# One transformer layer over 4096 tokens: order of work in four places changed

## The diff under test

- Step 3: four ups run ahead of the contexts and four behind them (before: one and four, and three behind `attn_out`); in step 15 the eighth up moves ahead of `attn_out`. ScalarE's order in step 3 follows.
- Even steps on VectorE: `parts(n, 3)` and `normalise1(s + 3)` move from between `softmax_top` and `turn_probs` to behind it, `parts(n, 5)` and `parts(n, 6)` each move one place back, and the cast of part 3 goes to ScalarE except in the last block.
- Gathers and the prefills before them run five and six chunks ahead instead of six and seven.
- TensorE runs 4, 4 and 9 unused products before the contexts of steps 0, 1 and 2.
- Behind the loop: TensorE turns the last chunk's normalised rows, in the place of the transposing DMA; `parts` of the last-but-one block are put in another order; the last four stores alternate between two queues.

```diff
@@ helpers @@
+        def turn2(c):
+            return 2 if c == NC - 1 else c
+        def bank_turned2(c):
+            return BANK_K if c == NC - 1 else BANK_FF
...
         def cast_on_dve(m):
-            return 2 if m == LAST - 1 else ON_ACT
+            return 2 if m == LAST - 1 else ON_ACT if m == LAST else ON_ACT - 1
@@ sync @@
-                if live(s + 7):
-                    prefill(s + 7)
+                if s >= 1 and live(s + 6):
+                    prefill(s + 6)
...
-            n2_turned(NC - 1)
             for p in range(2):
                 store(LAST - 1, p)
-            for t in range(BT):
+            for t in range(0, BT, 2):
                 sp.wait_ge(y_ready, 2 * LAST + t + 1)
@@ gpsimd @@
             deviation1(6)
-            gather(8)
             add_output_bias(5)
...
-                if live(s + 6):
-                    gather(s + 6)
+                if live(s + 5):
+                    gather(s + 5)
@@ vector, for s in range(3, NC), behind softmax_top(s) @@
                 elif n is not None:
-                    parts(n, 3)
                     normalise2(s - 1)
-                    if live(s + 3):
-                        normalise1(s + 3)
                 else:
                     normalise2(s - 1)
                 turn_probs(s)
...
                 elif n is not None:
+                    parts(n, 3)
                     parts(n, 4)
-                    parts(n, 5)
                 else:
                     if live(s + 3):
                         normalise1(s + 3)
                 scale_context(s)
                 turn_context(s)
                 if n is not None:
-                    parts(n, 6)
+                    parts(n, 5)
...
                 low_context(s)
                 if s == 3:
...
                     low_part2(s - 1)
-                    statistics1(s + 4)
                 elif n is not None:
+                    parts(n, 6)
+                    low_part2(s - 1)
                     parts(n, 7)
-                    low_part2(s - 1)
                     if live(s + 4):
                         statistics1(s + 4)
+                    if live(s + 3):
+                        normalise1(s + 3)
                 else:
...
                     parts(m, 0)
-                    low_part2(s - 1)
+                    if s < NC - 1:
+                        low_part2(s - 1)
                     parts(m, 1)
                     if s == NC - 1:
                         parts(m, 2)
+                        parts(m, 3)
+                        low_part2(s - 1)
                 residual(s)
                 statistics2(s)
                 aggregate2(s)
                 if s == 3:
+                    statistics1(s + 4)
                     parts(m, 1)
...
-            parts(LAST - 1, 3)
             parts(LAST - 1, 4)
             normalise2(NC - 1)
             parts(LAST - 1, 5)
-            low_part2(NC - 1)
             parts(LAST - 1, 6)
+            low_turned2(NC - 1)
             parts(LAST - 1, 7)
@@ scalar @@
-                    for f in range(ON_ACT, FB):
+                    for f in range(cast_on_dve(n), FB):
                         high_part(n, f)
...
                     exponentials(s)
-                    if live(s + 1):
+                    if live(s + 1) and s > 3:
                         keys(s + 1, 0)
                         values(s + 1)
                     gelu(m, 0)
...
                     gelu(m, 1)
-                    if s == NC - 1:
+                    if s == 3:
+                        values(s + 1)
+                    if s in (3, NC - 1):
                         gelu(m, 2)
                         gelu(m, 3)
                     high_context(s)
+                    if s == 3:
+                        keys(s + 1, 0)
...
-            high_part2(NC - 1)
+            high_turned2(NC - 1)
             high_part(LAST - 1, FB - 1)
...
+            for t in range(1, BT, 2):
+                act_e.wait_ge(y_ready, 2 * LAST + t + 1)
+                act_e.dma_start(out_v[2 * LAST + t // T, :, t % T, :], y[:, t // T, t % T, :])\
+                    .then_inc(y_stored[t // T], 16)
@@ tensor @@
                 if f == 0:
-                    if m >= 1:
+                    if m == LAST:
+                        pe.wait_ge(n2t_lo, 3)
+                        pe.wait_ge(n2_landed, 32 * (2 * m - 1))
+                    elif m >= 1:
                         pe.wait_ge(n2_landed, 32 * 2 * m)
...
+                    idle((4, 4, 9)[s], BANK_UP)
                     contexts(s)
                     values(s + 1)
                 elif m is not None:
...
-                    ahead = (1, 5) if live(s + 1) else (4, 7)
+                    ahead = (4, 8) if s in (3, NC - 1) else (1, 5)
                     for f in range(ahead[0]):
                         up(m, f)
                     contexts(s)
...
             down_part(LAST - 1, range(BT), range(0, 4))
-            down_part(LAST - 1, range(BT), range(4, FB))
+            down_part(LAST - 1, range(BT), range(4, 5))
+            turn_second(NC - 1)
+            down_part(LAST - 1, range(BT), range(5, FB))
             for f in range(FB):
                 up(LAST, f)
```

More of the change, by code:

```diff
@@ L216, in cast_on_dve @@
         def cast_on_dve(m):
-            return 2 if m == LAST - 1 else ON_ACT
+            return 2 if m == LAST - 1 else ON_ACT if m == LAST else ON_ACT - 1
         def casts_ahead(m):
             return sum(cast_on_dve(i) for i in range(m))
+        out_v = out.rearrange("(c t p) e -> c p t e", t=T, p=P)
         block = ctx.enter_context(nc.Block())
@@ L272, in values_placed @@
                                  v_sb[rows32, c % 2].rearrange("p t h x -> p t (h x)")).then_inc(vx_landed[c % 2], 16)
-            out_v = out.rearrange("(c t p) e -> c p t e", t=T, p=P)
             def store(m, p):
@@ L492, in low_turned2 @@
             def low_turned2(c):
-                dve.wait_ge(n2t_hi, c + 1)
+                dve.wait_ge(n2t_hi, turn2(c) + 1)
                 nc.vector.tensor_tensor(n2_t[:, KT:2 * KT, ring(c):ring(c) + CT],
-                                        ps[:, BANK_FF, :].rearrange("p (k n) -> p k n", k=KT),
+                                        ps[:, bank_turned2(c), :].rearrange("p (k n) -> p k n", k=KT),
                                         n2_t[:, 0:KT, ring(c):ring(c) + CT], ALU.subtract).then_inc(n2t_lo, 1)
@@ L894, in high_turned2 @@
             def high_turned2(c):
-                act_e.wait_ge(n2t_done, c + 1)
+                act_e.wait_ge(n2t_done, turn2(c) + 1)
+                if c == NC - 1:
+                    act_e.wait_ge(up_done, FB * (c // 2 - 1))
                 nc.scalar.activation(n2_t[:, 0:KT, ring(c):ring(c) + CT],
-                                     ps[:, BANK_FF, :].rearrange("p (k n) -> p k n", k=KT), ACT.Copy)\
+                                     ps[:, bank_turned2(c), :].rearrange("p (k n) -> p k n", k=KT), ACT.Copy)\
                     .then_inc(n2t_hi, 1)
@@ L979, in _ @@
                     high_context(s)
+                    if s == 3:
+                        keys(s + 1, 0)
                     if 3 < s < NC - 1:
                         high_part2(s - 1)
-                    if s < NC - 1:
+                    if 3 < s < NC - 1:
                         gelu(m, 2)
@@ L1154, in _, with idle @@
             pe.wait_ge(ones_ready, 1)
-            def idle(count):
+            def idle(count, bank=BANK_FF + 1):
                 for _ in range(count):
-                    mm(ps[:, BANK_FF + 1, 0:P], ones[:], ones[:], True, True)
+                    mm(ps[:, bank, 0:P], ones[:], ones[:], True, True)
             idle(WARMUP)
@@ L1172, in turn_second @@
                     pe.wait_ge(n1t_lo, BY_PE)
-                else:
+                elif c == 1:
                     pe.wait_ge(n2t_lo, c)
@@ L1176, in turn_second @@
                     for t in range(T):
-                        last = nc.tensor.transpose(ps[:, BANK_FF, k * CT + t * P:k * CT + (t + 1) * P],
+                        last = nc.tensor.transpose(ps[:, bank_turned2(c), k * CT + t * P:k * CT + (t + 1) * P],
                                                    n2[:, t, k * P:(k + 1) * P], id_sb[:])
@@ L1217, in _ @@
                         turn_first(s + 2)
+                    if s == 0:
+                        pe.wait_ge(bo_ready, 1)
+                    idle((4, 4, 9)[s], BANK_UP)
                     contexts(s)
@@ L1248, in _ @@
             down_part(LAST, range(BT), range(0, 5))
-            down_part(LAST, range(BT), range(5, FB))
+            down_part(LAST, range(BT), range(5, FB - 1))
+            down_part(LAST, range(BT), range(FB - 1, FB))
 def kernel(x, L0_tok_W, L0_tok_b, L0_attn_in_proj_weight, L0_attn_in_proj_bias, L0_attn_out_proj_weight,
```

## The program it belongs to

```python
# x: (16, 256) token ids; hidden size 256, 16 heads of 16, feed-forward 1024
h = take(W, x, axis=1) moved to (16, 256, 256), + b           # embedding by gather
h = h + attention(layernorm(h))    # softmax over the 16 rows of one column of x; the 256 columns are independent
h = h + ffn(layernorm(h))          # gelu(n @ T(W1).T + b1) @ T(W2).T + b2

def T(w):                          # ternary weights: -1, 0 or 1
    scale = max(mean(abs(w)), 1e-8)
    return clip(round(w / scale), -1, 1)
```

## Where the time went without the edit

| | |
|---|---|
| median time of 3 runs | 297.96 us |
| profiled execution, its time / its span | 298.64 / 296.7 us |
| TensorE (PE) busy | 268.9 us, 91% |
| VectorE (DVE) busy | 242.0 us, 82% |
| ScalarE (ACT) busy | 220.5 us, 74% |
| GpSimd (POOL) busy | 142.8 us, 48% |
| PE waiting for the turned probabilities | 14.0 us, 14 times, longest 3.9 us |
| PE waiting for a split part (`w` L613) | 2.1 us, 2 times, longest 1.9 us |

### One profiled run, no edit

How to read it: one execution, slowest core, us unless ns; L and a number is a source line. 1 busy time by engine, 2 the same in 40 slices (tenths; PEclk the granted TensorE clock), 3 DMA queues, 4 the chain that set the end, 5 groups by cost and what they waited for, 6 DMA issues and landing times.

```text
span 296.7 us, 9232 instructions
## 1 busy us (share of the span) xinstructions
PE 268.9 (91%) x3750; PEld 199.7 (67%) x3750; DVE 242.0 (82%) x480; ACT 220.5 (74%) x378; POOL 142.8 (48%) x155
## 2 busy tenths in 40 slices
PE   8996869594996999999999999999999999977996
PEld 8975657373475875787478757885688568634755
DVE  2879878979899689997999789978997699769483
ACT  5544687977778489976998699859995999395290
POOL 2884866794756275747565665244422311132100
PEclk9999988897798999999999999999999999998999
DMA  7646997876696759895959697739473754263502
GB/s 259 135 72 139 240 249 164 145 128 126 118 139 105 144 85 211 132 203 77 194 147 149 144 183 139 146 71 164 127 134 68 124 130 82 48 107 108 110 35 71
DMA packets 52810, 39.69 MB, mean 134 GB/s; under 512 B 31520, under 2 KB 44192, under 8 KB 52512
## 3 DMA queue, kind: packets, MB, share of 16 engines
q0 software_dynamic: 10944, 15.73, 34.9%
q1 hardware_dynamic: 40960, 22.44, 31.7%
q10 hardware_dynamic: 864, 0.93, 0.9%
HBM read 16.28 MB, written 4.19 MB: 69 GB/s over the span
## 4 chain that ended last, share of the span: by engine, by line
PE 37%; DVE 27%; issue 12%; ACT 11%; DMA 6%; POOL 5%; SPq 1%; ACTq 0%; POOLq 0%; DVEq 0%
PE ps L1010 36%; DVE row_max L502 5%; POOL hid L322 4%; DVE shifted L506 3%; ACT k_x L848 3%; DVE prob_t L512 3%; DMA hid<-in_table,idx_sb 3%; DMA hid<-in_rows 3%; DVE w L609 3%; DVE w L613 2%; ACT L877 2%; DVE hid L461 2%; ACT act L877 2%; DVE stats L467 2%; DVE n L442 1%
## 5 line engine op out<-in xcount | busy, mean ns | idle before, releaser
L1010 PE MATMUL ps<-t,w 128*128 128x256 bf16 x512 | 62.8, 281 | 2.2 <-DVE w L613 2.1
L848 ACT ACTIVATE k_x<-ps,cols_sb,k_down 128x256 f32<-128x256 f32 x124 | 59.8, 570 | 2.3 <-PE ps L1010 2.3
L1010 PE MATMUL ps<-n_t,t 128*128 128x512 f16 x256 | 60.4, 386 | 0.1
L322 POOL DMA_INDIRECT hid<-in_table,idx_sb x32 | 52.8, 1651 | 15.2 <-issue 8.2
L1010 PEld LDWEIGHTS ps<-t,w 128*128 128x128 f16 x512 | 51.0, 101 | 11.1 <-DVE w L613 3.0
L877 ACT ACTIVATE act<-ps,cols_sb 128x512 f32<-128x512 f32 x64 | 40.7, 704 | 8.5 <-PE ps L1010 8.4
L613 DVE TENSOR_TENSOR w<-act,w 128x512 f16<-128x512 f32 x64 | 42.8, 681 | 2.5 <-ACT w L885 1.5
L1010 PEld LDWEIGHTS ps<-n_t,t 128*128 128x128 bf16 x256 | 24.6, 99 | 27.9 <-issue 2.3
L338 POOL TENSOR_SCALAR var<-mom 128x2 f32<-128x2 f32 x16 | 4.7, 292 | 79.9 <-DVE mom L473 79.9
L1010 PE MATMUL ps<-n_t,w_hi 128*128 128x256 f16 x256 | 38.5, 273 | 0.3 <-DVE n_t L449 0.3
L1010 PE MATMUL ps<-v_x,prob_t 128*32 128x68 f32 x1024 | 19.7, 229 | 16.6 <-DVE prob_t L512 14.0
(11 more groups left out here) (93 smaller groups left out, 491.8 us busy)
## 6 DMA issues: line engine op xcount, KB each, us to landing
v_x<-v_sb SPq DMA_DIRECT2D x64, 68.0 KB
hid<-in_rows SPq DMA_DIRECT2D x16, 256.0 KB, 4.8
hid<-bo_all POOLq DMA_DIRECT2D x16, 256.0 KB, 6.3
hid<-in_rows POOLq DMA_DIRECT2D x16, 256.0 KB, 4.3
hid<-y POOLq DMA_DIRECT2D x12, 256.0 KB, 6.4
out<-hid SPq DMA_DIRECT2D x12, 256.0 KB, 3.1
w<-in_w SPq DMA_DIRECT2D x2, 1024.0 KB, 7.5
n_t<-n_parts SPq DMA_TRANSPOSE x52, 2.7
```

Source lines behind the costliest of these rows:

```text
L322: nc.gpsimd.indirect_dma_start(hid[:, tile(c, t)], None, table, bass.IndirectOffsetOnAxis(ap=idx_sb[:, c * T + t:c * T + t + 1], axis=0), ...
L848: last = nc.scalar.activation(k_x[:, c % 2, g, h, :], ps[:, BANK_K, g * CT:(g + 1) * CT], ACT.Identity, bias=cols_sb[:, col:col + 1], scal ...
L1010: return nc.tensor.matmul(o, l, r, start=start, stop=stop)
```

## A guess before measuring

The prediction took TensorE to bound the middle of the kernel. It added 9.4 us of losses to 298.0 us and took off 6 us of gains: 301.4 us, range 295.5 to 307, with slower by over 1% at 0.53.

## Measured

New time over old: 1.0301, so slower.

The changed kernel takes 307.5 us (median of 4 runs, 306.4 to 309.7) against 298.2 us before (a fourth run has joined the three given ahead): 3.0% slower, ratio 1.0301, 95% interval 1.0227 to 1.0375. The profiled executions have spans of 306.0 and 296.7 us, a difference of 9.3 us.

What follows compares the result with a forecast made beforehand.

Steps and rivals of the forecast that it cites:

- a wait of 1.9 us: Even steps: TensorE stands from 0.7 to 2.6 us after the contexts, until VectorE has split part 5; 1.9 us each.
- 0.4 us that TensorE no longer waits for probabilities: Even steps, before the contexts: VectorE turns the probabilities sooner, so TensorE's 0.42 us wait goes.
- the gains, put at 6 us: Sum of the savings expected in the first steps, the fourth contexts, step 4 and the end: 6 us.
- the first steps: Added idle products on TensorE may save 1 us of slow contexts.
- the fourth contexts: Ups ahead of them fill TensorE's 3.9 us wait, but VectorE is nearly full there: 0.5 us gained.
- step 4: Contexts start some 1.2 us sooner and the stretch after them may keep the full clock: 2.5 us gained in all.
- the end: Four parts split before the last residual, stores on two queues and less slow clock: 2 us gained.
- the sooner probabilities: Even steps: VectorE turns the probabilities sooner, removing TensorE's 0.42 us wait before the contexts.
- the lower clock behind the new wait: Rival: the new stall might also drop TensorE's granted clock, giving some 307 us; no chance of its own given.
- the losses, put at 9.4 us: Waits for part 5: 7.5 us in steps 6 to 14, net of sooner probabilities, and 1.9 us in step 4.

## Afterwards

### Why the prediction was right in direction and too low

**What made the kernel slower: right, and shown.** The main cause is the place of part 5's split in VectorE's order. Behind an even step's contexts TensorE has six down products that it can do, 0.7 us, and then needs part 5, which VectorE now splits only after it has normalised and turned the contexts; TensorE stands 1.85 us, in a kernel where it was busy for 30.1 of 30.8 us of a pair of steps. With that one subtraction moved back, all else of the change kept, the kernel took 298.2 us, the time of the kernel before (ratio 1.0002, 0.9965 to 1.004); the late split alone, made in the kernel before with part 6 behind it, cost 4.2% (1.0354 to 1.0485), 12.5 us. The prediction had a wait of 1.9 us from 0.7 to 2.6 us behind the contexts, less 0.4 us that TensorE no longer waits for probabilities, so 1.5 us for a pair of steps. The three pairs of steps from 7 to 13 grew by 1.51, 1.50 and 1.43 us. The last pair grew by 1.94 us, since TensorE had no wait for probabilities in step 14 before the change, so there were no 0.4 us to win.

**The step that failed: the gains, put at 6 us, came to 2.5 us at the most.** They were added up from the first steps, the fourth contexts, step 4 and the end. By the two profiles:

- The idle products in the first steps were to save 1 us. `row_max` of step 3 started 0.7 us sooner (66.38 us, 67.09 before), so this was nearly right.
- Up products ahead of the contexts of step 3, the fourth, were to bring 0.5 us. TensorE's wait was filled and it started the next scores 3.5 us sooner (79.59 us, 83.07 before), but `row_max` of step 4 won only 0.44 us in all (86.29 us, 86.73 before), so step 3 gave 0.3 us back. VectorE had drawn 2 us ahead, with the residual at 80.69 us instead of 82.75. Then it did the statistics that were moved behind the residual, some 0.65 us, and one of its casts beside a GpSimd subtraction took 1.38 us instead of 0.42: 1.6 of the 2 us.
- Step 4 was to bring 2.5 us: 1.2 us by sooner contexts, which came (1.57 us with the 0.44 above), and 1.3 us by the full clock behind them. The prediction said only that this stretch may keep the full clock, and gave no reason. TensorE came to the contexts sooner than before, so its wait was 2.67 us instead of 2.50, and it lost the clock as before; the contexts ran at a granted clock of 0.50. The stretch from the contexts to the next scores grew by 1.2 us; if its new wait is taken at the 1.9 us of the other steps, some 0.7 us of the 1.3 came.
- The end was to bring 2 us and brought 0.2. The parts of the last-but-one block were split 2.3 us sooner, as predicted. TensorE then stood 0.60 us for the last normalised rows and 1.07 us for part 6, which VectorE splits only behind the low part of those rows; the prediction had the first wait and missed the second. 0.6 us was left when the last block began. The last down products were also done in two groups, in an edit that the diff above leaves out, so that all four row tiles end together: their four additions run in one piece at the very end (302.30 to 303.72 us), where before three of them ran beneath TensorE's work. That took back 0.3 us.

The times of the runs allow less still. With part 5's split moved back and all else of the change kept, the expected 6 us and the sooner probabilities should have left some 290 us. It took 298.2 us, so by the interval they came to 1 us at the most. Where the rest of the 2.5 us goes in that kernel was not traced. With VectorE's even steps put back as they were and all the rest of the change kept, the kernel took 299.6 us, ratio 1.0025 (0.9985 to 1.0064): the rest of the change is worth nothing that can be measured.

**A cost that was named but not in the sum: the clock.** The prediction gave the lower clock behind the new wait as a rival, at 307 us. It came about in one even step of six: after step 6's wait of 2.41 us the granted clock was 0.65 for 4.3 us, which cost 1.5 us on the 26 products behind it. With 0.6 us of longer wait that pair of steps took 2.0 us more than the next. So the losses, put at 9.4 us, came to 11.8 us.

So the sum by the profiles reads: 1.9 us for step 4's wait (taken as in the other steps), 3.6 for step 6's with the clock, 4.4 for steps 8 to 12, 1.9 for step 14, 11.8 us in all, less gains of 2.5 us: 9.3 us, the difference of the spans. The prediction had 9.4 less 6. Its range ended at 307.0 and the kernel took 307.5.

### What to carry to other kernels

When an operation is moved behind another engine's answer, ask for each product that needs it how much work its engine has until then: here 0.7 us of work stood against 2.6 us of chain, on the engine that set the pace. The wait can be taken away at either end: by the order of the producer, or, by the order of the consumer: with the products of parts 2 to 4 done for all four row tiles first, and the layer norm early again, the kernel took 298.1 us though part 5 was still split late. An early gain counts only where the next engine in the chain is not full and where the bound engine does not merely wait longer, and lose its clock, at the next meeting point.

### What the runs showed of the hardware

TensorE's clock fell behind short waits, and not always. After the change, waits of 2.67 us (step 4) and 2.41 us (step 6) were followed by a granted clock of 0.50 over 2.1 us and 0.65 over 4.3 us, while waits of 1.76 to 1.85 us in steps 8 to 14 left it at 1.00. With only the layer norm elsewhere, it fell behind waits of 1.52 us (step 4), 1.90 us (step 6) and 1.85 us (step 8), to 0.60, 0.64 and 0.62. With TensorE's order changed as well, it stayed at 1.00 behind a wait of 2.66 us in step 4. So step 8's wait of 1.85 us cost its pair of steps 1.5 us where the clock stayed full and 3.2 us where it fell (32.27 and 33.95 us, against 30.76 before). The Trainium skill, "TensorE: Matmul & The Clock Gate", section "What's actually happening", says that the array's clock is either full or half of it, by how busy it has been; the 0.50 and the contexts' 2.04 us against 1.16 us agree with the lower level.

A VectorE cast of 128x512 from f32 to f16 took 1.38 us instead of 0.42 us while GpSimd subtracted at the same time (1.60 us there, 1.15 in its nine others). The timeline after the change:

```profile
83.06 0.41 DVE L615 CAST w<-act 128x512 f16<-128x512 f32 x1
83.50 0.69 DVE L619 TENSOR_TENSOR w<-act,w 128x512 f16<-128x512 f32 x1
83.61 1.60 POOL L366 TENSOR_TENSOR n_parts<-n,n_parts 128x512 f16<-128x512 f32 x1
84.11 1.38 DVE L615 CAST w<-act 128x512 f16<-128x512 f32 x1
```

The cast begins 0.5 us into the subtraction and ends 0.3 us behind its end; the longest cast before the change was 0.50 us. Before the change one such subtraction, at 86.16 us, took 1.51 us with no slow cast beside it. The Trainium skill, "VectorE: DVE Perf Modes", section "Two Vector instructions with no wait between them", names a second read interface to SBUF that VectorE shares with GpSimd, used by VectorE's two-port modes; these rows agree with that, but no run here separates the two operations, so the sharing is an inference.
